# Graph attention with a pre-norm on eight cores: another order of the head and of units 0 to 4, weights in longer runs, and eight more low planes on GpSimd

## The chip, the cores and the metric

The kernel runs on the 8 cores of one Trainium2 chip. Each core works alone on its own 512 of the 4096 rows of the output; nothing passes between cores. The metric is the device time of the slowest core in microseconds (us), as a median over runs.

## The reference, cut to what matters

```python
def layernorm(x):                       # no scale, no shift, eps 1e-5
    return (x - mean(x)) / sqrt(var(x) + 1e-5)

h = maximum(layernorm(x), 0)            # x: 4096 x 512, fp32
q = h @ W_q.T + b_q
k = h @ W_k.T + b_k
v = h @ W_v.T + b_v
z = (q @ k.T) / sqrt(512) * adj         # adj: 4096 x 4096, mostly zeros
z = where(z == 0, -10000, z)
out = x + relu(softmax(z, axis=1) @ v)
```

## The kernel before, in words

**What is computed.** With M = W_q^T W_k the scores are h M h^T and two edge terms from the biases, so that keys are the rows h themselves. A core makes M, projects its own 512 rows through it (g), scores g against all 4096 rows of h, and weighs h (not v) with the softmax; W_v comes last. Each fp32 operand is split into a high and a low fp16 plane; a product is three fp16 matmuls (high-high, low-high, high-low: `HI_LO`).

**Tiles and units.** h is 32 tiles of 128 rows (tile t). Eight tiles are a group (1024 keys), four tiles are half a group. A core has four blocks of 128 queries. A unit n (0 to 15) is group n // 4 with query block n % 4. For a unit TensorE does two score halves, `score(n, 0)` and `score(n, 1)` (12 matmuls each, into one of five z banks, line 460), and one `weigh(n)` (24 matmuls into an o bank, line 473). VectorE takes each score half out of its bank and multiplies it by adj (`evacuate`, L790), finds mask, maximum and exponent bias for the whole unit (`find_mask` L798, `find_max` L804, `find_exp_bias` L810 and L812; together `find_bias`), ScalarE makes the exponentials (`exp`, L639) and their high plane (`high_p`, L650), VectorE the low plane (`low_p`, L817), and a DMA transpose puts both planes into pT (`turn_p`, issued on L307), which `weigh` reads. `add_o` adds the result into o_sum.

**Making a tile of h.** VectorE: `row_stats(t)` (L741), then for four tiles `moments(b)` (L748 to L751, L734). GpSimd: `roots(b)`, 13 small dependent operations on 128x4 (L386 to L394) for the four reciprocal roots. ScalarE: `rectify(t)` (L602 or L605) into one of the four buffers r_buf and `high_h(t)` (L615 or L617). The low plane is `low_h(t)`: up to tile 15 on VectorE (L763, which also multiplies by the root), from tile `POOL_LOW_FROM` = 16 on GpSimd (L398; there ScalarE applies the root in `rectify`, which then waits for the roots). Last a DMA transpose into hT (`turn_h(t)`, L298). `score(n, half)` waits for the four transposes of its half: tiles 8 to 11 for `score(4, 0)`, 12 to 15 for `score(4, 1)`, 16 to 19 and 20 to 23 for `score(8, 0)` and `score(8, 1)`.

**What sets the order.** Everything is written out by hand, one list for each engine; an engine waits at the first instruction whose semaphore is not there. SyncE (SP) issues every DMA from one queue: the weights, x, adj, and all transposes.
- SP, head: slices 0 and 1 of W_k and W_q (256 KB each, a slice is 128 consecutive rows), b, four DMAs for x tiles 0 to 3, x tiles 4 to 7, slices 2 and 3, adj 0, x tiles 8 to 11, then `turn_h(0)` to `turn_h(3)`. Later `turn_h(8), turn_p(0), adj 4, turn_h(9), turn_p(1), turn_h(10), turn_h(11), adj 5, turn_p(2), turn_h(12..15)`, and from unit 4 for each n: `turn_p(n-1)`, adj n+2, the tiles of `LOW_IN[n]`.
- TensorE, head: for each weight slice e four fp32 products `product_m(e, d)` (L419) and two one-column `edge_row` (L428); then the total of the squares (L520), a broadcast (L524), four 1x1 transposes of an edge row (L528), and `project_g` (L442), first for the left 256 columns.
- TensorE, units: `score(0,0), score(1,0)`, the right half of `project_g`, `score(0,1), score(1,1)`, units 2 and 3, `weigh(0), weigh(1)`; from unit 4 `score(n,0), score(n,1), weigh(n-2)`.
- VectorE: `row_stats(12..15)` and `moments(3)` stand ahead of `evacuate(0, 1)`. `low_h(8)` to `low_h(15)` stand between the units 0 to 4; the last two, 14 and 15, stand behind `evacuate(4, 0)`.

Of the kernel before, what the change touches and what calls it, by code (L numbers as in the profile page):

```python
# [58 lines left out]
POOL_LOW_FROM = 16  # L59
# [3 lines left out]
def adj_preln_attention(nc, x, adj_t, wq, bq, wk, bk, wv_t, bv, out):  # L63
    ctx = ExitStack()
    with ctx:
# [114 lines left out]
        wq_loaded = [sem(f"wq_loaded{e}") for e in range(KC)]  # L180
        wk_loaded = [sem(f"wk_loaded{e}") for e in range(KC)]
        b_loaded = [sem(f"b_loaded{j}") for j in range(2)]
        x_first_loaded = [sem(f"x_first_loaded{t}") for t in range(QUAD)]
# [83 lines left out]
        def _(sp):  # L267
# [3 lines left out]
            def load_w(e):  # L271
                sp.dma_start(wk_all[:, e, :], wk[e * P:(e + 1) * P, :]).then_inc(wk_loaded[e], 16)
                sp.dma_start(wq_all[:, e, :], wq[e * P:(e + 1) * P, :]).then_inc(wq_loaded[e], 16)

            def load_first_x(t):
                sp.dma_start(h_all[:, t, :], x_quads[0][:, t, :]).then_inc(x_first_loaded[t], 16)
# [38 lines left out]
            for t in range(QUAD):  # L315
                load_first_x(t)
            load_x(1)
            load_w(2)
            load_w(3)
# [14 lines left out]
            turn_h(8)  # L334
            turn_p(0)
            load_adj(4)
            turn_h(9)
            turn_p(1)
            turn_h(10)
            turn_h(11)  # L340
            load_adj(5)
            turn_p(2)
# [24 lines left out]
        @block_ctx.gpsimd  # L367
        def _(pool):
            gp = nc.gpsimd
            gp.memset(zeros[:, :], 0.0).then_inc(zeros_ready, 1)  # L370
            gp.memset(ident[:, :], 0.0).then_inc(ident_zero, 1)
            pool.wait_ge(ident_zero, 1)
            gp.affine_select(out=ident[:, :], in_=ident[:, :], compare_op=ALU.not_equal, fill=1.0,
                             base=0, pattern=[[-1, P]], channel_multiplier=1).then_inc(ident_ready, 1)
            gp.memset(ones[:, :], 1.0).then_inc(ones_ready, 1)

            def roots(b):
                tiles = ROOTS[b]
                span = slice(tiles[0], tiles[-1] + 1)
                r, done = rstd[:, span], POOL_ROOT_OPS * b  # L380
                pool.wait_ge(guess_ready, 3 * b + 3)
                for i in range(3):
                    at = done + 4 * i
                    if i:
                        pool.wait_ge(root_seq, at)
                    gp.tensor_tensor(newton[:, span], r, r, ALU.mult).then_inc(root_seq, 1)  # L386
                    pool.wait_ge(root_seq, at + 1)
                    gp.tensor_tensor(newton[:, span], newton[:, span], var_eps[:, span], ALU.mult).then_inc(root_seq, 1)
                    pool.wait_ge(root_seq, at + 2)
                    gp.tensor_scalar(newton[:, span], newton[:, span], -0.5, 1.5, ALU.mult, ALU.add).then_inc(root_seq, 1)  # L390
                    pool.wait_ge(root_seq, at + 3)
                    root = gp.tensor_tensor(r, newton[:, span], r, ALU.mult).then_inc(root_seq, 1)
                pool.wait_ge(root_seq, done + POOL_ROOT_OPS)
                gp.tensor_tensor(shift[:, span], neg_mean[:, span], r, ALU.mult).then_inc(rstd_ready, 1)  # L394

            def low_h(t):
                pool.wait_ge(h_hi_ready, t + 1)
                gp.tensor_tensor(h_pair[:, t, LO, :], r_of(t), h_pair[:, t, HI, :], ALU.subtract).then_inc(pool_lo_ready, 1)  # L398

            for b in range(5):  # L400
                roots(b)
            for t in range(16, 19):
# [12 lines left out]
        def _(pe):  # L415
            def product_m(e, d):
                pe.wait_ge(wk_loaded[e], 16)
                pe.wait_ge(wq_loaded[e], 16)
                mm = pe.matmul(m_bank[d][:, :], wq_all[:, e, d * P:(d + 1) * P], wk_all[:, e, :],  # L419
                               start=(e == 0), stop=(e == KC - 1))  # L420
                if e == KC - 1:
                    mm.then_inc(m_ready, 1)

            def edge_row(bank, w, w_loaded, j, e):

                pe.wait_ge(w_loaded[e], 16)
# [88 lines left out]
            product_m(KC - 1, 0)  # L515
            edge_row(u_bank, wq_all, wq_loaded, 1, KC - 1)
# [3 lines left out]
            pe.matmul(total_bank, ones[:, :], scalar_part[:, :], start=True, stop=True).then_inc(total_ready, 1)  # L520
            product_m(KC - 1, 1)
            product_m(KC - 1, 2)
            pe.wait_ge(row_copied, 2)
            pe.matmul(u_bank[:, :], ones[0:1, :], edge_rows[0:1, 1, :], start=True, stop=True).then_inc(u_row_ready, 1)  # L524
            product_m(KC - 1, 3)
# [3 lines left out]
            mm.then_inc(edge_ready, 1)  # L529
            pe.wait_ge(moved[0][0], 16 * QUAD)  # L530
# [20 lines left out]
            for n in range(QT, UNITS):  # L551
                score(n, 0)
                score(n, 1)
# [4 lines left out]
                if n < UNITS - 1:  # L558
                    weigh(n - 2)
# [20 lines left out]
        def _(act):  # L580
            sc = nc.scalar

            def square(i, w, loaded, j, e):
                act.wait_ge(loaded[e], 16)
# [8 lines left out]
            def rectify(t):  # L593
# [3 lines left out]
                elif t >= 3 * QUAD:  # L597
                    act.wait_ge(h_lo_ready, t - R_BUFS + 1)
# [68 lines left out]
            squares_of(2)  # L667
            rectify(0)
            rectify(2)
            squares_of(3)  # L670
# [28 lines left out]
            for t in range(12, 14):  # L699
# [30 lines left out]
        def _(dve):  # L730
# [181 lines left out]
            for k in range(KC):  # L912
                low_m(k)
# [134 lines left out]
```

## Time and profile before

| | us |
|---|---|
| three runs | 244.73, 281.29, 246.13; median 246.13 |
| profiled execution, its time | 243.94 |
| its span, slowest core (core 1) | 242.1 |
| spans of the eight cores | 238.5 to 242.1 |
| TensorE busy in the span | 224.2 (93%) |
| VectorE, ScalarE, GpSimd busy | 155.6, 105.7, 52.0 |

The profile shows one execution. "Idle before" is the time an engine stood still ahead of an instruction, with what ended it. The granted clock of TensorE is 1.00 at its full level (2.4 GHz) and 0.50 at the lower (1.2 GHz). All times below are from the start of the span of core 1.

### The profile page before, as it was taken

How to read it: one execution, taken by the hardware profiler on the slowest of the kernel's cores; microseconds unless marked ns; L12 is line 12 of the kernel's file. 1: busy time of each engine (PE TensorE's matmuls, PEld its weight loads, DVE VectorE, ACT ScalarE, POOL GpSimd, SP SyncE). 2: the span in 40 equal slices, each digit the busy share in tenths (PEclk: the TensorE clock that was granted, in tenths of full speed). 3: DMA queues.
4: the chain of work that ended last, by engine and by line, in shares of the span. 5: the costliest groups of instructions: out<-in, count | busy, mean ns of one | idle time of the engine just before them, and what ended most of it. 6: DMA issues, size and time to landing. Idle time of an engine off the chain costs nothing.

```text
span 242.1 us, 3127 instructions; the slowest of 8 cores (238.5 to 242.1 us)
## 1 busy us (share of the span) xinstructions
PE 224.2 (93%) x1042; PEld 106.2 (44%) x1042; DVE 155.6 (64%) x326; ACT 105.7 (44%) x181; POOL 52.0 (21%) x128
## 2 busy tenths in 40 slices
PE   8979999999779459999998999999999999889993
PEld 6222375754334114444443444444444444345672
DVE  0196296869998306887879578585294966662643
ACT  4227765273798001366764483293816404050000
POOL 1037000137100000357552542653000000000000
PEclk9999979999999967999999999999999999999999
DMA  6998999992589999189999659649565446413201
GB/s 154 194 371 268 197 334 194 328 332 87 104 217 181 194 170 241 21 165 113 204 205 209 173 99 223 121 135 173 122 106 138 107 89 171 87 27 59 83 37 56
DMA packets 73951, 39.26 MB, mean 162 GB/s; under 512 B 68048, under 2 KB 68304, under 8 KB 72912
## 3 DMA queue, kind: packets, MB, share of 16 engines
q1 hardware_dynamic: 73936, 39.07, 71.0%
q8 instruction: 8, 0.13, 0.3%
q14 instruction: 7, 0.06, 0.2%
HBM read 21.24 MB, written 1.05 MB: 92 GB/s over the span
## 4 chain that ended last, share of the span: by engine, by line
PE 56%; DVE 5%; DMA 5%; issue 2%; SPq 2%; ACT 2%; POOL 0%; ACTq 0%; DVEq 0%
PE o_bank L473 26%; PE z_bank L460 24%; PE z_bank L499 4%; DMA hT<-h_all 3%; DMA pT<-p_pair 2%; SPq L298 2%; DVE s_buf L804 1%; PE z_bank L473 1%; ACT r_buf L605 1%; DVE s_buf L790 1%; PE ht_bank L487 1%; DVE mask L798 1%; DVE h_all L763 1%; POOL h_all L398 0%; DVE r_buf L872 0%
## 5 line engine op out<-in xcount | busy, mean ns | idle before, releaser
L460 PE MATMUL z_bank<-hT,g_pair 128*128 128x512 f16 x384 | 88.5, 387 | 7.5 <-DMA hT<-h_all 7.5
L473 PE MATMUL o_bank<-h_all,pT 128*128 128x512 f16 (+1 forms) x384 | 83.4, 373 | 2.8 <-DMA pT<-p_pair 2.8
L460 PEld LDWEIGHTS z_bank<-hT,g_pair 128*128 128x128 f16 x384 | 37.7, 99 | 55.4 <-issue 11.2
L473 PEld LDWEIGHTS o_bank<-h_all,pT 128*128 128x128 f16 x384 | 37.6, 98 | 46.1 <-DMA pT<-p_pair 3.8
L639 ACT ACTIVATE s_buf<-s_buf,exp_bias,kappa 128x1024 f32<-128x1024 f32 x16 | 19.8, 1240 | 64.8 <-DVE neg_exp_bias L812 64.8
L790 DVE SCALAR_TENSOR_TENSOR s_buf<-z_bank,q_bias,adj_buf 128x512 f32<-128x512 f32 x32 | 23.7, 747 | 34.8 <-PE z_bank L460 34.5
L386 POOL TENSOR_TENSOR newton<-rstd 128x4 f32<-128x4 f32 x24 | 9.3, 387 | 90.4 <-DVE rstd L734 89.2
L741 DVE BATCH_NORM_STATS2 stats<-h_all 128x6 f32<-128x512 f32 x32 | 20.2, 680 | 11.9 <-DMA h_all<-x 11.7
L398 POOL TENSOR_TENSOR h_all<-r_buf,h_all 128x512 f16<-128x512 f32 x16 | 20.4, 1279 | 16.8 <-ACT h_all L617 16.8
L817 DVE TENSOR_TENSOR p_pair<-s_buf,p_pair 128x1024 f16<-128x1024 f32 x16 | 19.5, 1219 | 6.3 <-ACT p_pair L650 6.3
L605 ACT ACTIVATE r_buf<-h_all,shift,rstd 128x512 f32<-128x512 f32 x16 | 12.9, 809 | 18.0 <-POOL shift L394 18.0
L419 PE MATMUL z_bank<-hT 128*128 128x512 f32 x32 | 16.5, 623 | 1.3 <-DMA hT<-wq 1.3
L804 DVE CUSTOM_DVE_ANT_0 s_buf<-s_buf,mask,z_max 128x1024 f32<-128x1024 f32 x12 | 17.2, 1430 | 0.4
L650 ACT CAST p_pair<-s_buf 128x1024 f16<-128x1024 f32 x16 | 16.7, 1045 | 0.5
L798 DVE TENSOR_SCALAR mask<-s_buf,masked_z 128x1024 f32<-128x1024 f32 x16 | 13.0, 811 | 0.5
L617 ACT CAST h_all<-r_buf 128x512 f16<-128x512 f32 x16 | 9.9, 618 | 1.4
L831 DVE SCALAR_TENSOR_TENSOR o_sum<-o_sum,fade,o_bank 128x512 f32<-128x512 f32 (+1 forms) x12 | 8.6, 718 | 2.7 <-PE o_bank L473 2.7
L499 PE MATMUL z_bank<-wv_pair,o_pair 128*128 128x512 f16 (+1 forms) x48 | 9.9, 352 | 0.3 <-issue 0.3
L419 PEld LDWEIGHTS z_bank<-hT 128*128 128x128 f32 x32 | 5.2, 190 | 11.3 <-issue 9.2
L657 ACT ACTIVATE o_pair<-ht_bank 128x512 f16<-128x512 f32 (+1 forms) x4 | 2.2, 538 | 16.3 <-PE ht_bank L487 16.3
L587 ACT ACTIVATE pT<-hT 128x512 f32<-128x512 f32 x8 | 5.0, 622 | 9.1 <-DMA hT<-wk 8.7
L763 DVE SCALAR_TENSOR_TENSOR h_all<-r_buf,rstd,h_all 128x512 f16<-128x512 f32 x12 | 8.4, 744 | 0.4 <-ACT h_all L615 0.4
(108 smaller groups left out, 186.1 us busy)
## 6 DMA issues: line engine op xcount, KB each, us to landing
adj_buf<-adj_t SPq DMA_DIRECT2D x16, 512.0 KB, 5.0
h_all<-x SPq DMA_DIRECT2D x7, 1024.0 KB, 9.9
hT<-wk SPq DMA_DIRECT2D x4, 256.0 KB, 6.9
hT<-wq SPq DMA_DIRECT2D x4, 256.0 KB, 7.3
h_all<-x SPq DMA_DIRECT2D x4, 256.0 KB, 8.3
wv_all<-wv_t SPq DMA_DIRECT2D x1, 1024.0 KB, 8.6
wv_all<-x SPq DMA_DIRECT2D x1, 1024.0 KB, 6.5
out<-wv_all SPq DMA_DIRECT2D x3, 256.0 KB, 2.4
```

The source lines that it names most:

```text
L398: gp.tensor_tensor(h_pair[:, t, LO, :], r_of(t), h_pair[:, t, HI, :], ALU.subtract).then_inc(pool_lo_ready, 1)
L419: mm = pe.matmul(m_bank[d][:, :], wq_all[:, e, d * P:(d + 1) * P], wk_all[:, e, :], start=(e == 0), stop=(e == KC - 1))
L460: mm = pe.matmul(z_bank[i % Z_BANKS][:, :], g_pair[:, b, k, c * P:(c + 1) * P], hT[:, k_group % 2, half, a, k, :], start=(k == 0 and m == ...
L473: mm = pe.matmul(bank[:, cols], pT[n % 2][:, b, j, :], h_pair[:, GROUP_TILES * k_group + j, a, cols], start=(j == 0 and m == 0), stop=(j = ...
L499: mm = pe.matmul(y_bank[n][:, cols], o_pair[c % 2][:, a, k, :], wv_pair[:, b, k, cols], start=(k == 0 and m == 0), stop=(k == KC - 1 and m ...
L639: sc.activation(s_buf[n % S_BUFS][:, :], s_buf[n % S_BUFS][:, :], ACT.Exp, bias=exp_bias[:, n:n + 1], scale=kappa[:, 0:1], accum_out=p_sum ...
L650: sc.copy(p_pair[n % 2][:, 0, :], s_buf[n % S_BUFS][:, :]).then_inc(p_hi_ready, 1)
L741: v.bn_stats(stats[:, t, :], h_all[:, t, :]).then_inc(stats_ready, 1)
L790: v.scalar_tensor_tensor(out=s_buf[n % S_BUFS][:, cols], in0=z_bank[i % Z_BANKS][:, :], scalar=q_bias[:, n % QT:n % QT + 1], in1=adj_buf[n ...
L798: v.tensor_scalar(mask[:, :], s_buf[n % S_BUFS][:, :], 0.0, masked_z[:, 0:1], ALU.is_equal, ALU.mult).then_inc(mask_ready, 1)
L804: v.tensor_tensor_reduce(out=s, in0=s, in1=mask[:, :], scale=1.0, scalar=LOWEST if n < QT else z_max[:, n - QT:n - QT + 1], op0=ALU.add, o ...
L817: v.tensor_tensor(p_pair[n % 2][:, 1, :], s_buf[n % S_BUFS][:, :], p_pair[n % 2][:, 0, :], ALU.subtract).then_inc(p_lo_ready, 1)
```

## The change

The weights come in two pieces instead of four: piece 0 is every fourth row (2 KB runs, 8 KB apart), piece 1 is the three rows between (6 KB runs), 768 KB for each matrix, and both stand ahead of x. x tiles 0 to 3 come in two DMAs instead of four. Low planes of tiles 8 to 15 move from VectorE to GpSimd. TensorE's total comes ahead of the last products, the 1x1 transposes ahead of the broadcast; `weigh(2)` goes between `score(4,0)` and `score(4,1)`. The other lists follow. The diff, cut:

```diff
-POOL_LOW_FROM = 16
+POOL_LOW_FROM = 8
@@ sync
+            wk_rows = wk.rearrange("(p e) d -> p e d", e=KC)
+            wq_rows = wq.rearrange("(p e) d -> p e d", e=KC)
+            def load_w(i):
+                es = slice(0, 1) if i == 0 else slice(1, KC)
+                sp.dma_start(wk_all[:, es, :], wk_rows[:, es, :]).then_inc(wk_loaded[i], 16)
+                sp.dma_start(wq_all[:, es, :], wq_rows[:, es, :]).then_inc(wq_loaded[i], 16)
+            def load_first_x(i):
+                ts = slice(2 * i, 2 * i + 2)
+                sp.dma_start(h_all[:, ts, :], x_quads[0][:, ts, :]).then_inc(x_first_loaded[i], 16)
             load_w(1)
-            for t in range(QUAD):
-                load_first_x(t)
+            load_first_x(0)
+            load_first_x(1)
             load_x(1)
-            load_w(2)
-            load_w(3)
             load_adj(0)
...
             load_adj(3)
-            turn_h(8)
             turn_p(0)
             load_adj(4)
-            turn_h(9)
+            turn_h(8)
             turn_p(1)
-            turn_h(10)
-            turn_h(11)
             load_adj(5)
+            for t in range(9, 12):
+                turn_h(t)
             turn_p(2)
@@ gpsimd
-            for b in range(5):
+            for b in range(3):
                 roots(b)
+            low_h(8)
+            low_h(9)
+            roots(3)
+            for t in range(10, 16):
+                low_h(t)
+            roots(4)
@@ tensor
             edge_row(w_row_bank, wk_all, wk_loaded, 0, KC - 1)
-            product_m(KC - 1, 0)
-            edge_row(u_bank, wq_all, wq_loaded, 1, KC - 1)
...
             pe.matmul(total_bank, ...)
+            product_m(KC - 1, 0)
+            edge_row(u_bank, wq_all, wq_loaded, 1, KC - 1)
             product_m(KC - 1, 1)
             product_m(KC - 1, 2)
-            pe.wait_ge(row_copied, 2)
-            pe.matmul(u_bank[:, :], ...)
-            product_m(KC - 1, 3)
+            pe.wait_ge(row_copied, 1)
             pe.wait_ge(factors_ready, 1)
             for d in range(KC):
                 mm = pe.matmul(w_bank[:, d:d + 1], ...)
             mm.then_inc(edge_ready, 1)
+            pe.wait_ge(row_copied, 2)
+            pe.matmul(u_bank[:, :], ...)
+            product_m(KC - 1, 3)
...
             for n in range(QT, UNITS):
                 score(n, 0)
+                if n == QT:
+                    weigh(n - 2)
                 score(n, 1)
...
-                if n < UNITS - 1:
+                if QT < n < UNITS - 1:
                     weigh(n - 2)
@@ scalar
+            squares_of(3)
             rectify(0)
             rectify(2)
-            squares_of(3)
...
-            for t in range(QUAD, 2 * QUAD):
-                rectify(t)
             act.wait_ge(scale_ready, 1)
             for k in range(KC):
                 high_m(k)
+                rectify(QUAD + k)
...
-            for t in range(12, 14):
+            for t in range(12, 16):
                 rectify(t)
                 high_h(t)
             exp(3)
             high_p(3)
-            for t in range(14, 16):
-                rectify(t)
-                high_h(t)
@@ vector
-            for t in range(QUAD, 2 * QUAD):
-                row_stats(t)
-            moments(1)
...
+            for t in range(QUAD, 2 * QUAD):
+                row_stats(t)
             for t in range(QUAD):
                 low_h(t)
+            moments(1)
...
-            for k in range(KC):
-                low_m(k)
+            low_m(0)
+            low_m(1)
+            low_m(2)
...
             dot_u(0)
-            dot_u(1)
-            for t in range(QUAD, 2 * QUAD):
-                low_h(t)
+            low_m(3)
+            for c in range(1, QT):
+                dot_u(c)
+            low_h(QUAD)
             for c in range(KC):
                 low_g(0, c)
-            dot_u(2)
-            dot_u(3)
+            for t in range(QUAD + 1, 2 * QUAD):
+                low_h(t)
...
-            for t in range(12, 16):
-                row_stats(t)
-            moments(3)
             evacuate(0, 1)
             find_bias(0)
-            low_h(8)
             evacuate(1, 1)
             find_bias(1)
             low_p(0)
+            row_stats(12)
+            low_p(1)
+            for t in range(13, 16):
+                row_stats(t)
+            moments(3)
             evacuate(2, 0)
             evacuate(2, 1)
-            low_h(9)
             find_bias(2)
-            low_p(1)
-            low_h(10)
-            low_h(11)
+            low_p(2)
             evacuate(3, 0)
             evacuate(3, 1)
             find_bias(3)
-            low_p(2)
-            low_h(12)
-            low_h(13)
             add_o(0)
             low_p(3)
 
             for n in range(QT, UNITS):
                 evacuate(n, 0)
-                if n == QT:
-                    low_h(14)
-                    low_h(15)
                 evacuate(n, 1)
```

`b_q` and `b_k` are laid out to match the rows of the weight pieces.

## Rows read from the trace of the kernel before

**Rows 1.** TensorE's waits over the span: total, times, longest
```profile
PE z_bank L460 <- DMA hT<-h_all: 7.5, 2, 6.3
PE o_bank L473 <- DMA pT<-p_pair: 2.8, 2, 2.7
PE z_bank L419 <- DMA hT<-wq: 1.3, 1, 1.3
```

**Rows 2.** Chain that ended last, around `score(4, 1)`: start us, us, what
```profile
81.45 0.75 DVE s_buf L790
82.20 1.33 DVE h_all L763 x2
83.53 0.57 SPq L298
84.11 0.04 issue
84.15 3.37 DMA hT<-h_all
87.52 0.14 issue
87.66 5.28 PE z_bank L460 x12
```

**Rows 3.** Windows: per engine busy us (instructions); then PEclk, DMA share, GB/s
```profile
78.00:84.00 6.00, 3.32 (x16) 1.29 (x14) 2.07 (x3) 0.81 (x2) 0.00 (x0) 1.00 0.98 214
84.00:90.00 6.00, 2.35 (x6) 0.87 (x7) 0.00 (x0) 0.00 (x0) 0.00 (x0) 0.70 1.00 182
```

**Rows 4.** The same chain later, at `score(8, 1)`
```profile
130.00 3.06 DMA hT<-h_all
133.07 0.14 issue
133.21 2.75 PE z_bank L460 x12
```

**Rows 5.** Timeline of TensorE, head
```profile
17.44 1.10 PE L419 MATMUL z_bank<-hT 128*128 128x512 f32 x2 [1.27 <-DMA hT<-wq]
30.54 1.05 PE L528 MATMUL o_bank<-ones,p_pair 1*128 1x1 f32 x8
31.52 1.84 PE L442 MATMUL o_bank<-hT,o_sum 128*128 128x256 f16 x9
49.47 15.70 PE L460 MATMUL z_bank<-hT,g_pair 128*128 128x512 f16 x72
```

**Rows 6.** Windows of SP alone: PEclk, DMA share, GB/s
```profile
2.00:4.00 2.00, 1.00 0.85 247
8.00:10.00 2.00, 1.00 0.82 94
10.00:12.00 2.00, 1.00 0.99 371
32.00:34.00 2.00, 0.50 1.04 336
```

**Rows 7.** Timeline of VectorE, units 0 to 3
```profile
51.77 2.46 DVE L741 BATCH_NORM_STATS2 stats<-h_all 128x6 f32<-128x512 f32 x4
54.89 0.74 DVE L790 SCALAR_TENSOR_TENSOR s_buf<-z_bank,q_bias,adj_buf 128x512 f32<-128x512 f32 x1
61.72 1.21 DVE L817 TENSOR_TENSOR p_pair<-s_buf,p_pair 128x1024 f16<-128x1024 f32 x1
```

**Rows 8.** Timeline of GpSimd: in `roots(3)`, and two `low_h`
```profile
55.91 0.57 POOL L392 TENSOR_TENSOR rstd<-newton,rstd 128x4 f32<-128x4 f32 x1
56.56 1.18 POOL L386 TENSOR_TENSOR newton<-rstd 128x4 f32<-128x4 f32 x1
115.47 1.15 POOL L398 TENSOR_TENSOR h_all<-r_buf,h_all 128x512 f16<-128x512 f32 x1
```

**Rows 9.** Timeline of VectorE: three of the `find_max`
```profile
56.46 1.22 DVE L804 CUSTOM_DVE_ANT_0 s_buf<-s_buf,mask 128x1024 f32<-128x1024 f32 x1
94.54 1.28 DVE L804 CUSTOM_DVE_ANT_0 s_buf<-s_buf,mask,z_max 128x1024 f32<-128x1024 f32 x1
115.49 2.21 DVE L804 CUSTOM_DVE_ANT_0 s_buf<-s_buf,mask,z_max 128x1024 f32<-128x1024 f32 x1
```

**Rows 10.** Timeline of SP: issues of transposes
```profile
63.01 1.99 SPq L307 DMA_TRANSPOSE pT<-p_pair  x1
75.39 3.81 SPq L307 DMA_TRANSPOSE pT<-p_pair  x1
79.24 6.22 SPq L298 DMA_TRANSPOSE hT<-h_all  x4
```

**Rows 11.** DMA issues by line: median us to landing
```profile
hT<-h_all SPq DMA_TRANSPOSE x32, 3.4
pT<-p_pair SPq DMA_TRANSPOSE x16, 4.5
```

More of the change, by code:

```diff
@@ L178, in adj_preln_attention @@
         turns_of_o = [(c, range(KC), ht_bank) for c in range(QT - 1)] + [(QT - 1, range(0, 2), ht_bank), (QT - 1, range(2, KC), o_bank[0])]
-        wq_loaded = [sem(f"wq_loaded{e}") for e in range(KC)]
-        wk_loaded = [sem(f"wk_loaded{e}") for e in range(KC)]
+        wq_loaded = [sem(f"wq_loaded{i}") for i in range(2)]
+        wk_loaded = [sem(f"wk_loaded{i}") for i in range(2)]
         b_loaded = [sem(f"b_loaded{j}") for j in range(2)]
-        x_first_loaded = [sem(f"x_first_loaded{t}") for t in range(QUAD)]
+        x_first_loaded = [sem(f"x_first_loaded{t}") for t in range(2)]
         x_loaded = [sem(f"x_loaded{g}") for g in range(QUADS)]
@@ L269, in _ @@
             out_rows = out.rearrange("(p t) d -> p t d", t=QT)
[L271 to L276, printed above, removed]
+            wk_rows = wk.rearrange("(p e) d -> p e d", e=KC)
[7 more added lines that the diff above has]
+                sp.dma_start(h_all[:, ts, :], x_quads[0][:, ts, :]).then_inc(x_first_loaded[i], 16)
             def load_x(g):
@@ L416, in product_m @@
             def product_m(e, d):
-                pe.wait_ge(wk_loaded[e], 16)
-                pe.wait_ge(wq_loaded[e], 16)
+                pe.wait_ge(wk_loaded[min(e, 1)], 16)
+                pe.wait_ge(wq_loaded[min(e, 1)], 16)
                 mm = pe.matmul(m_bank[d][:, :], wq_all[:, e, d * P:(d + 1) * P], wk_all[:, e, :],
@@ L424, in edge_row @@
             def edge_row(bank, w, w_loaded, j, e):
-                pe.wait_ge(w_loaded[e], 16)
+                pe.wait_ge(w_loaded[min(e, 1)], 16)
                 pe.wait_ge(b_loaded[j], 16)
@@ L520, in _ @@
             pe.matmul(total_bank, ones[:, :], scalar_part[:, :], start=True, stop=True).then_inc(total_ready, 1)
+            product_m(KC - 1, 0)
+            edge_row(u_bank, wq_all, wq_loaded, 1, KC - 1)
             product_m(KC - 1, 1)
             product_m(KC - 1, 2)
-            pe.wait_ge(row_copied, 2)
-            pe.matmul(u_bank[:, :], ones[0:1, :], edge_rows[0:1, 1, :], start=True, stop=True).then_inc(u_row_ready, 1)
-            product_m(KC - 1, 3)
+            pe.wait_ge(row_copied, 1)
             pe.wait_ge(factors_ready, 1)
@@ L529, in _ @@
             mm.then_inc(edge_ready, 1)
+            pe.wait_ge(row_copied, 2)
+            pe.matmul(u_bank[:, :], ones[0:1, :], edge_rows[0:1, 1, :], start=True, stop=True).then_inc(u_row_ready, 1)
+            product_m(KC - 1, 3)
             pe.wait_ge(moved[0][0], 16 * QUAD)
@@ L583, in square @@
             def square(i, w, loaded, j, e):
-                act.wait_ge(loaded[e], 16)
+                act.wait_ge(loaded[min(e, 1)], 16)
                 if i >= 4:
@@ L596, in rectify @@
                     act.wait_ge(pool_lo_ready, t - R_BUFS - POOL_LOW_FROM + 1)
-                elif t >= 3 * QUAD:
-                    act.wait_ge(h_lo_ready, t - R_BUFS + 1)
                 elif t >= 2 * QUAD:
@@ L737, in row_stats @@
                 if t < QUAD:
-                    dve.wait_ge(x_first_loaded[t], 16)
+                    dve.wait_ge(x_first_loaded[t // 2], 16)
                 elif t % QUAD == 0:
@@ L1026 @@
     x, adj = given["x"], given["adj"]
-    shared = {"wq": given["L0_gnn_W_q"], "bq": given["L0_gnn_b_q"].reshape(KC, P).T,
-              "wk": given["L0_gnn_W_k"], "bk": given["L0_gnn_b_k"].reshape(KC, P).T,
+    shared = {"wq": given["L0_gnn_W_q"], "bq": given["L0_gnn_b_q"].reshape(P, KC),
+              "wk": given["L0_gnn_W_k"], "bk": given["L0_gnn_b_k"].reshape(P, KC),
               "wv_t": given["L0_gnn_W_v"].T, "bv": given["L0_gnn_b_v"]}
```

## The prediction

> **What bounds the kernel now.** I read the waits of TensorE first, because it is busy for 93% of the span: an edit is worth what it removes from TensorE's idle time or from time at its lower clock. The idle time is short and in few places [rows 1]: 7.5 us for tiles of h, 6.3 of it at once, 2.8 us for a transposed pT, 1.3 us for W_q. From 133.21 us on the trace shows no wait of `score` or `weigh`, so what TensorE gains or loses ahead of `score(8, 1)` passes whole to the end.
>
> The chain of waits shows what ends the long one [rows 2]. TensorE has done `score(4, 0)` at 81.3; VectorE takes it out (81.45), then makes the low planes 14 and 15 (82.20 to 83.53), SP issues their transposes, the last lands at 87.52, and `score(4, 1)` starts at 87.66. The windows show a second loss [rows 3]: the granted clock is 0.70 over 84 to 90 us. The 12 matmuls of `score(4, 1)` take 5.28 us [rows 2], those of `score(8, 1)` 2.75 [rows 4] with the last one's tail. The hole therefore costs 6.3 us of idleness and about 2.7 of half clock, and `score(4, 1)` ends at 92.9. The other wait for tiles is small, but it matters here: `score(8, 1)` starts at 133.21 when its tiles land at 133.07 [rows 4], 40.3 us after `score(4, 1)` ended; TensorE alone would have needed some 39.1.
>
> **The head.** TensorE stands still for 1.3 us before it starts slice 2 [rows 5]. Both weights ahead of x removes that wait if 1.5 MB land in the some 6 us that slice 0 takes (six fp32 matmuls of 0.95 us each): 5.7 us are left. At 371 GB/s, seen for x runs [rows 6], it takes 4.2 us. So -1.3. Against it stands piece 0. Before, the first 0.5 MB were contiguous blocks and moved at 247 GB/s; now they are 2 KB runs 8 KB apart. The trace has this pattern in the first x tile: 94 GB/s for two microseconds, then 371 for the following tiles of the same pattern [rows 6]. At 94 GB/s the 0.52 MB take 5.6 us instead of 2.1, at 371 nothing is lost: bounds 0 and +3.5. I take +1.3, nearer to the fast row because only the first of four such DMAs was slow. x lands later, by the 1 MB that now goes ahead of it (2.8 us at 371) less what longer runs save; its transposes had some 1 to 2 us in hand before `project_g` at 31.52 [rows 5], and the squares and low planes are moved forward. Head: 0, bounds -1.3 and +2.2.
>
> At 32 to 34 us the clock is 0.50 [rows 6], right behind the 1x1 transposes at 30.54 and through the first 18 matmuls of `project_g`; that costs about 1.6 us. The transposes now stand ahead of a broadcast and a full fp32 product. Whether the fall goes no row tells; I take 0, bounds -1.6 and +1.6 (it lasts as long again, if TensorE has to wait for x there).
>
> The later lists of the head (`moments(1)`, `low_m`, `dot_u`, `low_h(5..7)` behind `low_g`) run beside `project_g` and `score(0, 0)`. `turn_h(7)` starts near 43 or 44, lands 3.4 later [rows 11], and the first reader, `score(0, 1)`, is at 49.47 [rows 5]: cover 2 us, cost nothing.
>
> **Units 0 to 3, VectorE.** Before, `row_stats(12..15)` and `moments(3)` stood ahead of `evacuate(0, 1)` (51.77 to 54.89, 3.1 us) [rows 7], though the bank was full at 52.1 (49.47 plus a half score of 2.6). Now it is taken at 52.1. Unit's bias: evacuate 0.66, mask 0.78, maximum 1.27, bias 0.25, about 3.0 us. `exp` and `high_p` 2.4. Clean, this gives biases at 55.1 and 58.1. But GpSimd now makes low planes 8 and 9 at the same time.
>
> **What GpSimd costs.** The rows show that the two get in each other's way: a step of `roots` that takes 0.20 us takes 1.18 while `find_max` runs from 56.46, 0.57 while `find_mask` runs [rows 8, 9]; and `find_max`, 1.22 to 1.28 alone, takes 2.21 when `low_h` starts at 115.47 just ahead of it [rows 8, 9]. So each of the eight moved planes takes 0.67 us from VectorE and puts 1.16 on GpSimd, and can hold a mask, a maximum or a `low_p` by up to 0.95. (The Trainium skill, SBUF — State Buffer, Who interferes with whom, says that VectorE and GpSimd share a port pair as an exclusive lock, when VectorE reads two SBUF inputs or runs a 2-port mode; the trace agrees: 2.21 against 1.28. By that rule alone eight holds would cost 7.6 us, more than the 5.4 that VectorE gives away.) I take 1.1 us for the two holds possible in unit 0 (bounds 0 and 1.9), and about 1.2 for tiles 10 to 12.
>
> Step by step then: bias of unit 0 at 56.2, of unit 1 at 59.2; `low_p(0)` ends 60.4 (before 62.9 [rows 7]), one `row_stats`, `low_p(1)` ends 62.8 (exp and high plane from 59.2 hold it to 61.7), three `row_stats` and moments to 65.4, both halves of unit 2 to 66.8, bias 69.2, `low_p(2)` 72.4 to 73.6 (71.6 without the hold by plane 10). GpSimd: `roots(3)` stands ahead of planes 10 to 15 and cannot start before 65.4; 3.9 us alone, 6.7 beside mask and maximum as before; I take 5.8, so 71.2. Plane 10 to 72.4, plane 11 to 74.8, planes 12 to 15 at ScalarE's pace of 1.42 and with two holds: 76.0, 78.0, 80.4, 81.6 (clean: 15 at 78.7).
>
> SP: `turn_h(10)` 72.4, `turn_h(11)` 74.85, `turn_p(2)` 76.1 to 78.1 or 79.9 (issue 1.99 in an empty queue, 3.81 in a full one), then four issues of 1.3 to 1.55 [rows 10]: the last starts at 82.0 to 84.6 and lands 3.4 later [rows 11], at 85.4 to 88.
>
> TensorE: units 2 and 3 end at 65.2 as before. `weigh(0)` follows at 65.3 (pT lands 4.9 after `low_p(0)`): the wait of 2.7 [rows 1] goes. `weigh(1)`: `turn_p(1)` is issued behind `turn_p(0)`, adj 4 and `turn_h(8)` at 64.8, lands at 69.3 to 70.8, so 70.5 to 75.7. `score(4, 0)` waits for tile 11: 74.85 + 3.4 = 78.2, a new wait of 2.5, ends 80.8. `weigh(2)` waits for its pT (76.1 + 4.5 to 6 = 80.6 to 82.1): 81.2 to 86.4. `score(4, 1)` finds tile 15 about then: 86.6 to 89.2. Before it ended at 92.9: **-3.7**. Bounds: with no hold and an empty queue TensorE runs through from 65.2, 10.4 + 2.6 + 5.2 + 2.6, and ends at 85.9 (-7.0); with every hold and a full queue it ends at 91.3 (-1.6).
>
> **Where the gain can stop.** `weigh(2)` out of the way saves TensorE another 5.2 us up to `score(8, 1)`, but that is not what `score(8, 1)` waits for. Its tiles come by a chain that starts with `evacuate(4, 1)`: bias, four `row_stats`, moments 4, roots 4, tiles 16 to 18, exp 5, tile 19, roots 5, tile 20, exp 6, tiles 21 to 23, transposes. It took 40.3 us. A wait of VectorE for `score(5, 1)` in it goes (-1.0 at most); a mask and a maximum of unit 5 now fall on roots 4 (+1.8 at most). I take 0. TensorE, which arrives at about 36 us (33.7 of its own work and one or two us more for pT 5, held by the DMA of b_v), waits 4 to 5 us there. So the ending follows the end of `score(4, 1)`, and no more. Behind it nothing changes.
>
> **Sum.** Head 0, clock in the head 0, `score(4, 1)` -3.7, the way to `score(8, 1)` 0: -3.7 us. The profiled execution took 243.94, so 240.2 on its scale. The three values that lie together (243.94, 244.73, 246.13) have the middle 244.7; 281.29 is far off. On that scale: **241.0 us**. A measurement of this kernel can tell about 2%, 4.9 us.
>
> **Rivals.**
> Large gain: the holds between VectorE and GpSimd hardly meet, because `find_mask`, `find_max` and `low_p` fill only half of VectorE's time, the head's wait is really gone and piece 0 comes quickly. Then -5.5 (half way to the bound of -7.0) -1.3 and half of the 1.6 of clock: -7.6, 237.1 us. For it: low planes cost VectorE nothing any more and the queue is emptier. Against it: `roots(3)` ahead of plane 10 puts all six planes behind the moments of unit 2.
>
> Slower: piece 0. If both matrices come at the 94 GB/s of [rows 6], TensorE starts 3.5 us later (+2.2 net in the head), x is later too, TensorE then waits in front of `project_g` and the low clock there lasts twice as long (+1.6); `score(4, 1)` gains only its lower end, -1.6, and the wait at `score(8, 1)`, if it comes to 5 us, lets the clock fall as the hole at 81 did (+2.6). Together +4.8, 249.5 us. It decides from about 1.5 MB/7.7 us, that is, if TensorE's first real product starts later than 7 us. Against it: the following tiles of x, of the same pattern, moved at 371.
>
> Given back: the new wait at `score(8, 1)` takes all. The chain of 40.3 us becomes 42.1 by the holds on roots 4, and the clock falls in that wait (2.6): -3.7 + 1.8 + 2.6 = +0.7, 245.4 us. For it: the hole at 81.3 had the clock fall 5 us after the last matmul. Against: the estimated wait is 4 to 5 us, and 2.7 us at 65.2 had no fall.
>
> **Chances.** Forecast 0.50, large gain 0.28, given back 0.12, slower 0.10. The range leaves out the extremes of the second and third: 236.0 to 246.8. Faster by over 2%: all of the large gain and a quarter of the forecast's own spread, 0.41. Slower by over 2% needs 249.6: over half of the slower case and the tail of the one given back, 0.08. Within: 0.51.
>
> **What would show it.** TensorE's first product at about 6 us instead of 4.5, and no wait for W_q. Half clock near 32 us still there. Waits of some 2.5 us in front of `score(4, 0)`, next to none at `score(4, 1)`, 4 to 5 us at `score(8, 1)` with DMA hT as the releaser; `score(8, 1)` starting near 129.5. `find_mask` and `find_max` rows of over 1.7 us in units 0 to 3. I am wrong if `score(4, 1)` starts before 84 or after 89, if the distance from its end to `score(8, 1)` is not 39 to 42 us, or if a wait longer than 1 us stands behind `score(8, 1)`.

## The result, and the profile after

The changed kernel takes 246.8 us (median of 20 runs, 245.5 to 261.6), the kernel before 246.1 (20 runs). The ratio is 1.0041, 95% interval 1.0022 to 1.0059: no gain, about 1 us lost, where 3.7 us less were forecast. Ratios here and below compare fast executions alone: in a slow one the cores of a die run at a lower clock and the time is some per cent longer, and the profiled execution of e6 below was a slow one. The profiled execution took 246.0 us with a span of 244.2 on core 5, the slowest; core 1 had been the slowest before, with 242.1.

TensorE's waits on core 5: total, times, longest, as in [rows 1].

```profile
PE z_bank L469 <- DMA hT<-h_all: 6.2, 2, 5.6
PE z_bank L428 <- DMA hT<-wq: 3.9, 2, 3.2
PE o_bank L482 <- DMA pT<-p_pair: 2.0, 3, 1.5
```

The reader sees nearly the list of before. One long wait for tiles of h is left; the wait for W_q has grown from 1.3 to 3.9 us. What looks the same is not the same, as the timeline of TensorE on core 5 shows (start, us, engine, line).

```profile
14.59 1.66 PE L428 MATMUL z_bank<-hT 128*128 128x512 f32 x2 [3.21 <-DMA hT<-wq]
...
36.15 2.13 PE L451 MATMUL o_bank<-hT,o_sum 128*128 128x256 f16 x9
...
80.93 2.75 PE L469 MATMUL z_bank<-hT,g_pair 128*128 128x512 f16 x12 [0.60 <-DMA hT<-h_all]
85.14 5.35 PE L482 MATMUL o_bank<-h_all,pT 128*128 128x512 f16 x24 [1.46 <-DMA pT<-p_pair]
90.33 7.93 PE L469 MATMUL z_bank<-hT,g_pair 128*128 128x512 f16 x36
...
124.44 2.75 PE L469 MATMUL z_bank<-hT,g_pair 128*128 128x512 f16 x12
132.80 5.24 PE L469 MATMUL z_bank<-hT,g_pair 128*128 128x512 f16 x12 [5.60 <-DMA hT<-h_all]
```

The second slice of products starts at 14.59 instead of about 10.3, the projection at 36.15 instead of 31.52 [rows 5]. The hole of 6.3 us at `score(4, 1)` is gone: `weigh(2)` runs there from 85.14, and `score(4, 1)` follows at 90.33, at full clock. But `score(8, 1)` now waits 5.60 us where it waited 1.2 before, starts at 132.80 (before 133.21 [rows 4]) and takes 5.24 instead of 2.75. A window of core 5 has the clock beside it, at half (us, PEclk, DMA share, GB/s):

```profile
132.00:136.00 4.00, 0.50 0.83 143
```

The chain of waits on core 5 gives the two ends of that: the second weight piece, issued at 3.07 and landed 11.39 us later, and the end of `score(4, 1)`.

```profile
3.07 11.39 DMA hT<-wq
14.46 0.14 issue
14.59 1.66 PE z_bank L428 x2
...
90.49 2.60 PE z_bank L469 x12
93.09 0.02 issue
93.12 0.76 DVE s_buf L796
...
129.55 3.11 DMA hT<-h_all
132.66 0.14 issue
132.80 5.24 PE z_bank L469 x12
```

So against core 1 of before: head +4.6, from the projection to the end of `score(4, 1)` 56.9 instead of 61.4, that is -4.5, from there to the start of `score(8, 1)` 39.7 instead of 40.3, that is -0.6, half clock in `score(8, 1)` +2.5. The sum is +2.0, and the spans differ by 2.1. In the mean of the eight cores the same four terms are smaller: +2.6, -3.05, -0.05 and +1.95, together +1.45, and the spans differ by 1.5.

The head is not the same on all cores. On five it is piece 0 that is late (first product at 6.2 to 8.9, where the eight cores had 4.3 to 5.4 before), on three piece 1, as here. It is worst on four of eight, and the metric takes the slowest:

| start of the projection, us | core 0 | 1 | 2 | 3 | 4 | 5 | 6 | 7 |
|---|---|---|---|---|---|---|---|---|
| before | 32.3 | 31.5 | 32.6 | 31.5 | 32.0 | 32.1 | 31.7 | 32.4 |
| changed | 31.8 | 36.3 | 36.5 | 33.2 | 33.4 | 36.2 | 36.3 | 33.3 |

The holds between VectorE and GpSimd are there, near their price. VectorE on core 5, units 0 to 3 (the second row, of unit 1, is one that was not held):

```profile
58.15 2.06 DVE L810 CUSTOM_DVE_ANT_0 s_buf<-s_buf,mask 128x1024 f32<-128x1024 f32 x1
62.07 1.23 DVE L810 CUSTOM_DVE_ANT_0 s_buf<-s_buf,mask 128x1024 f32<-128x1024 f32 x1
...
76.19 2.17 DVE L823 TENSOR_TENSOR p_pair<-s_buf,p_pair 128x1024 f16<-128x1024 f32 x1 [2.48 <-ACT p_pair L660]
...
79.72 1.33 DVE L804 TENSOR_SCALAR mask<-s_buf,masked_z 128x1024 f32<-128x1024 f32 x1
81.09 2.06 DVE L810 CUSTOM_DVE_ANT_0 s_buf<-s_buf,mask 128x1024 f32<-128x1024 f32 x1
```

and GpSimd in the same stretch:

```profile
57.95 1.18 POOL L401 TENSOR_TENSOR h_all<-r_buf,h_all 128x512 f16<-128x512 f32 x1 [1.72 <-ACT h_all L627]
59.37 1.86 POOL L401 TENSOR_TENSOR h_all<-r_buf,h_all 128x512 f16<-128x512 f32 x1 [0.24 <-ACT h_all L627]
...
77.66 6.50 POOL L401 TENSOR_TENSOR h_all<-r_buf,h_all 128x512 f16<-128x512 f32 x4 [0.38 <-ACT h_all L627]
```

Two maxima take 2.06 instead of 1.23, a mask 1.33 instead of 0.75, a `low_p` 2.17 instead of 1.23: 3.2 us held in all.

### The profile page after: what moved, and what is told of

Same layout as the page of the kernel before. It is cut to its first block, busy times and chain, and to the rows that moved or that the text cites. A ratio compares the mean times of both kernels' runs of the same rounds, so it can differ in the third digit from the quotient of the medians.

```text
span 244.2 us, 3122 instructions; the slowest of 8 cores (239.6 to 244.2 us)
## 1 busy us (share of the span) xinstructions
PE 225.8 (92%) x1042; PEld 106.2 (43%) x1042; DVE 152.7 (63%) x318; ACT 106.1 (43%) x181; POOL 62.7 (26%) x136
## 4 chain that ended last, share of the span: by engine, by line
PE 63%; DVE 13%; DMA 8%; POOL 6%; ACT 4%; issue 3%; SPq 2%; ACTq 0%
PE z_bank L469 22%; PE o_bank L482 21%; PE z_bank L428 5%; DMA hT<-wq 5%; PE z_bank L508 4%; DVE s_buf L810 3%; DVE stats L747 3%; DMA pT<-p_pair 3%; PE o_bank L451 3%; PE ht_bank L451 2%; POOL h_all L401 2%; DVE s_buf L796 2%; ACT r_buf L615 2%; DVE mask L804 2%; PE ht_bank L437 2%
## 5 line engine op out<-in xcount | busy, mean ns | idle before, releaser
L401 POOL TENSOR_TENSOR h_all<-r_buf,h_all 128x512 f16<-128x512 f32 x24 | 32.1, 1343 | 21.3 <-ACT h_all L627 21.2
L823 DVE TENSOR_TENSOR p_pair<-s_buf,p_pair 128x1024 f16<-128x1024 f32 x16 | 20.5, 1282 | 15.2 <-ACT p_pair L660 15.2
L615 ACT ACTIVATE r_buf<-h_all,shift,rstd 128x512 f32<-128x512 f32 x24 | 19.5, 812 | 20.6 <-POOL shift L397 20.6
L389 POOL TENSOR_TENSOR newton<-rstd 128x4 f32<-128x4 f32 x24 | 8.2, 340 | 77.3 <-DVE rstd L740 76.0
L428 PE MATMUL z_bank<-hT 128*128 128x512 f32 x32 | 17.7, 663 | 3.9 <-DMA hT<-wq 3.9
L810 DVE CUSTOM_DVE_ANT_0 s_buf<-s_buf,mask,z_max 128x1024 f32<-128x1024 f32 x12 | 16.2, 1349 | 0.4
L627 ACT CAST h_all<-r_buf 128x512 f16<-128x512 f32 x24 | 14.9, 620 | 2.1
L787 DVE TENSOR_TENSOR g_pair<-mask,g_pair 128x256 f16<-128x256 f32 x8 | 3.4, 429 | 5.4 <-ACT g_pair L641 5.4
```

What stands on the lines that cost most here:

```text
L615: sc.activation(r_of(t), h_all[:, t, :], ACT.Relu, bias=shift[:, t:t + 1], scale=rstd[:, t:t + 1]).then_inc(r_ready, 1)
L810: v.tensor_tensor_reduce(out=s, in0=s, in1=mask[:, :], scale=1.0, scalar=LOWEST if n < QT else z_max[:, n - QT:n - QT + 1], op0=ALU.add, o ...
L823: v.tensor_tensor(p_pair[n % 2][:, 1, :], s_buf[n % S_BUFS][:, :], p_pair[n % 2][:, 0, :], ALU.subtract).then_inc(p_lo_ready, 1)
```

## The experiments

Each was timed beside the kernel before on the same chip; the ratio is to that kernel, below 1 is faster. e1 to e4 share one chip, e5 to e8 a second, e10 to e12 a third, so between these groups compare ratios and not times. The ratio of e6 rests on three executions.

| run | edit | us | ratio, 95% interval |
|---|---|---|---|
| e1_old_load | changed kernel, loading as before | 244.6 | 0.9992 (0.9965 to 1.0019) |
| e2_new_load_alone | before, loading as changed | 247.9 | 1.0106 (1.0056 to 1.0155) |
| e3_weigh6_between | changed, `weigh(6)` between the halves of unit 8 | 245.2 | 0.9976 (0.9946 to 1.0005) |
| e4_old_load_weigh6 | e1 and e3 | 243.0 | 0.9902 (0.9881 to 0.9923) |
| e5_contiguous_ahead | changed, pieces of contiguous rows, still ahead of x | 243.5 | 0.9967 (0.9934 to 1.0) |
| e6_strided_slices | changed, old order of loading, slices of every fourth row | 248.2 | 1.0138 (1.0072 to 1.0204) |
| e7_weigh2_alone | before, `weigh(2)` between the halves of unit 4 | 244.8 | 1.0045 (1.0019 to 1.0071) |
| e8_gpsimd_low_alone | before, low planes 8 to 15 on GpSimd | 243.9 | 0.9984 (0.9954 to 1.0013) |
| e10_old_load_three | e4 and `weigh(10)` between the halves of unit 12 | 237.8 | 0.9679 (0.9635 to 0.9724) |
| e11_before_three | before, `weigh(2)`, `(6)`, `(10)` so | 240.0 | 0.9772 (0.9721 to 0.9823) |
| e12_contiguous_three | e5 and the same three | 237.7 | 0.9674 (0.9632 to 0.9717) |

**The loading.** Two theories: the late second piece costs the slowest core its 4.6 us (1), or the loading does not matter (2). The first experiment undoes the loading in the changed kernel.

```diff
-            wk_rows = wk.rearrange("(p e) d -> p e d", e=KC)
-                sp.dma_start(wk_all[:, es, :], wk_rows[:, es, :]).then_inc(wk_loaded[i], 16)
+                sp.dma_start(wk_all[:, e, :], wk[e * P:(e + 1) * P, :]).then_inc(wk_loaded[e], 16)
...
             load_x(1)
+            load_w(2)
+            load_w(3)
```

> The changed kernel with the weights and x tiles 0 to 3 loaded as before the change (four contiguous slices, two of them behind x); all else as changed. Theory 1 (the late second weight piece costs the slowest core about 4.6 us in the head, and the units keep what is left): left half of the projection starts at 31 to 32 us on every core, score(4,1) ends at 88 to 89 instead of 92.9 to 93.1, but score(8,1) still waits 5 to 6 us and runs at half clock, so 243 to 244 us where the kernel before has about 246, ratio 0.985 to 0.995. Theory 2 (the loading is not what matters, slow cores are only noise): as the changed kernel, ratio 1.00 to 1.006.

The second puts only the new loading into the kernel before.

> The kernel before with only the new loading (two pieces for each matrix, every fourth row first, both ahead of x, x tiles 0 to 3 in two DMAs). Theory 1: the second slice of products starts at 12 to 15 us on several cores instead of 10.4, the projection starts 2 to 5 us later on the slowest core; ratio 1.010 to 1.02. Theory 2: ratio 0.995 to 1.005.

Measured: e2 loses 1.06%, and the slowest core starts the projection at 37.26. TensorE on its core 5:

```profile
14.53 2.05 PE L422 MATMUL z_bank<-hT 128*128 128x512 f32 x2 [2.77 <-DMA hT<-wq]
37.26 1.22 PE L445 MATMUL o_bank<-hT,o_sum 128*128 128x256 f16 x9
```

e1 comes back to the time of before, not below it. The projection starts at 32.0 to 34.7, earlier than in the changed kernel but not at the 31 to 32 expected, and the gain of the units does not arrive. The waits of TensorE on its slowest core, 3, and the chain there:

```profile
PE z_bank L466 <- DMA hT<-h_all: 8.3, 3, 6.2
PE z_bank L425 <- DMA hT<-wq: 2.1, 1, 2.1
```

```profile
127.77 3.30 DMA hT<-h_all
131.07 0.14 issue
131.21 4.00 PE z_bank L466 x9
```

Theory 1 is right that the loading costs time and that `score(8, 1)` waits 5.7 to 6.7 us at half clock behind it; its number for what is left (0.985 to 0.995) was too hopeful. In the mean of the cores of e1, against the kernel before, the projection starts 1.1 us later, `score(4, 1)` ends 3.4 us sooner after it, the way to `score(8, 1)` takes 0.4 more, and `score(8, 1)` itself 2.3 more: +0.4. Without the new loading the rest of the change, taken together, is worth nothing that can be measured.

Which part of the loading? Two further kernels separate the order from the pattern of rows.

```diff
 # e5: both pieces ahead of x, contiguous rows
+                es, rows = (slice(0, 1), slice(0, P)) if i == 0 else (slice(1, KC), slice(P, DIM))
+                sp.dma_start(wk_all[:, es, :], wk[rows, :].rearrange("(e p) d -> p e d", p=P)).then_inc(wk_loaded[i], 16)
 # e6: old order, four slices, each every fourth row
+                sp.dma_start(wk_all[:, e, :], wk_rows[:, e, :]).then_inc(wk_loaded[e], 16)
```

> The changed kernel, its order and its two pieces kept (both ahead of x), but the rows as before: piece 0 is rows 0 to 127 in one block, piece 1 rows 128 to 511 in 2 KB runs, each partition's three rows 256 KB apart. Theory A (it is the amount ahead of the second product: 1.5 MB do not land in the 6 us that slice 0 lasts): piece 1 still lands at 10 to 14 us, the wait for it is there on four of eight cores, ratio to before 1.002 to 1.006. Theory B (it is the pattern, rows 8 KB apart): piece 1 lands by 10 us on all cores, projection at 30 to 32 us, ratio 0.99 to 0.998.

> The changed kernel with four slices in the old order (two ahead of x, two behind x tile 7), each slice now every fourth row (2 KB runs 8 KB apart). Theory A: as e1_old_load, ratio 0.997 to 1.002, because only 0.5 MB stand between slice 0 and the second product. Theory B: the first slices land 1 to 3 us later than in e1_old_load, ratio 1.004 to 1.012.

e6, with the old order and rows 8 KB apart, is as slow as anything measured here (1.0138, where e1 with the same order has 0.9992, intervals apart); e5, with the new order and contiguous rows, is not slower than e1, and faster than the changed kernel (0.9967 beside 1.0041). So it is the pattern that costs, and not the order: Theory B. Theory A is right in one point: in e5 too the 1.5 MB do not all land in time, and the 30 to 32 us that Theory B expected on all cores did not come. Its core 6 waits for them:

```profile
14.26 2.04 PE L425 MATMUL z_bank<-hT 128*128 128x512 f32 x2 [2.62 <-DMA hT<-wq]
35.28 1.15 PE L448 MATMUL o_bank<-hT,o_sum 128*128 128x256 f16 x9
```

Over the eight cores of e5 the projection starts at 31.0 to 35.3, in e1 at 32.0 to 34.7. Of e6 only the times are used. How often a core is hit shows over all the other profiles: with rows 8 KB apart (changed kernel, e2, e3) the projection starts later than 35 us on 13 of 24 cores, with contiguous rows (the kernel before, e1, e4, e5, e7, e8, e10, e11, e12) on 2 of 72. One thing stays open. With contiguous rows the mean start is 32.0, 32.0, 32.1 and 33.1 in the four kernels with TensorE's head list of before (before, e7, e8, e11), and 33.1 to 33.4 in the five with the changed list (e1, e4, e5, e10, e12). So the new order of the head may itself cost up to 1 us; no run changes it alone.

**What the units gained, and where it went.** `weigh(2)` alone, in the kernel before:

```diff
                 score(n, 0)
+                if n in (QT,):
+                    weigh(n - 2)
                 score(n, 1)
...
-                if n < UNITS - 1:
+                if n < UNITS - 1 and n not in (QT,):
                     weigh(n - 2)
```

> The kernel before with one edit: weigh(2) between score(4,0) and score(4,1). Theory: the 6.3 us hole is filled, the clock does not fall there, score(4,1) starts at 86 to 88 as before and ends 2 us earlier (90 to 91); the distance from its end to the start of score(8,1) stays at 39 to 41 us, so score(8,1) starts 2 us earlier with a wait of 5 us or more, and the half clock behind it takes 2 to 2.6 us back: ratio 0.995 to 1.002. Rival (TensorE's order was what cost): 5 to 7 us less, ratio 0.97 to 0.98.

TensorE on its slowest core, 5:

```profile
82.98 5.35 PE L473 MATMUL o_bank<-h_all,pT 128*128 128x512 f16 x24 [1.63 <-DMA pT<-p_pair]
88.17 7.93 PE L460 MATMUL z_bank<-hT,g_pair 128*128 128x512 f16 x36
...
131.82 4.05 PE L460 MATMUL z_bank<-hT,g_pair 128*128 128x512 f16 x12 [6.40 <-DMA hT<-h_all]
```

The hole is filled with useful work and `score(4, 1)` has the full clock, and yet the kernel is 0.45% slower, a little more than the 0.995 to 1.002 expected. `score(8, 1)` starts 97.5 to 100.0 us after the projection, where it was 97.9 to 101.7 before: taking 5 us of TensorE's work out of the stretch behind `score(4, 1)` does not shorten that distance. The time comes out as a wait of 6.2 to 6.8 us at `score(8, 1)`, and there the clock falls as it did in the first hole: 4.05 to 4.98 instead of 2.75. I had expected `score(4, 1)` to end 2 us earlier, and the distance from there to `score(8, 1)` to stay. In the mean of the cores it ended 1.1 us earlier after the projection, since `weigh(2)` itself waits up to 1.6 for its pT, and the distance grew from 39.8 to 40.6. With 1.85 more for `score(8, 1)` that is +1.6 us, beside the 1.1 measured. Why the distance grew was not followed.

The other half of the units' part alone, low planes 8 to 15 on GpSimd:

```diff
-POOL_LOW_FROM = 16
+POOL_LOW_FROM = 8
...
-            low_h(8)
...
-                if n == QT:
-                    low_h(14)
-                    low_h(15)
```

> The kernel before with only the low planes of tiles 8 to 15 moved to GpSimd (its list as in the change; nothing else reordered). The tiles 14 and 15 no longer wait for score(4,0). Theory: score(4,1) starts 1 to 3 us earlier, mask and maximum of units 0 to 3 are held two to four times by up to 0.95 us; the gain passes to score(8,1) or is lost in its wait: ratio 0.985 to 1.0. Rival (the holds cost more than the moved work gives): 1.005 to 1.015.

TensorE on its core 0:

```profile
80.64 2.75 PE L466 MATMUL z_bank<-hT,g_pair 128*128 128x512 f16 x12
88.15 5.20 PE L466 MATMUL z_bank<-hT,g_pair 128*128 128x512 f16 x12 [4.76 <-DMA hT<-h_all]
```

No difference (0.9984). The wait at `score(4, 1)` is 4.7 to 5.7 instead of 6.3, yet `score(4, 1)` starts no earlier after the projection (53.7 to 56.4, before 54.1 to 56.1). TensorE comes 1.1 us later to `score(4, 0)` in the mean: the waits for pT ahead of it are 2.5 to 3.2 instead of 2.2 to 2.7, and the clock fell behind them on three cores (before on one); this is part of the 1.1, the rest was not followed. The expected 1 to 3 us did not come, and the rival's loss neither.

**Closing the place where it is given back.** If the gain of the units sits in the wait at `score(8, 1)`, then `weigh(6)`, whose pT has landed long before tile 23, must fit there as `weigh(2)` did in unit 4.

```diff
                 score(n, 0)
-                if n == QT:
+                if n in (QT, 2 * QT):
                     weigh(n - 2)
                 score(n, 1)
...
-                if QT < n < UNITS - 1:
+                if n not in (QT, 2 * QT, UNITS - 1):
                     weigh(n - 2)
```

> The changed kernel with weigh(6) put between score(8,0) and score(8,1), as the change did with weigh(2) in unit 4. Theory 1 (the gain of the units is given back in the wait of 5 to 6 us at score(8,1) and the half clock behind it, 2 to 2.5 us more): both go, 246.8 - 7 = 239 to 241 us, ratio to before 0.97 to 0.98. Rival (the chain through VectorE, ScalarE, GpSimd and the DMA queue is late in all of the units 8 to 15, and the wait only moves to the next score): ratio 0.995 to 1.005, a wait of some us in score(9,0) or weigh(7).

> Both edits: the old loading and weigh(6) between the halves of unit 8. If the two losses are independent: the sum of the gains, 246.8 - 3 - 7 = 236 to 238 us, ratio 0.96 to 0.97. If TensorE then runs into the next late chain, 239 to 241.

Both are faster than their partner without the edit (e3 0.9976 beside 1.0041, e4 0.9902 beside 0.9992), by 1.6 and 2.2 us, where 7 were expected. The wait at `score(8, 1)` is gone on all cores of both (0.7 to 1.5 us at `weigh(6)`, for VectorE to empty its bank, take its place on most), but the next one in the same place of unit 12 has appeared. TensorE on core 2 of e4:

```profile
165.35 2.75 PE L466 MATMUL z_bank<-hT,g_pair 128*128 128x512 f16 x12
171.45 4.85 PE L466 MATMUL z_bank<-hT,g_pair 128*128 128x512 f16 x11 [3.34 <-DMA hT<-h_all]
```

`score(12, 1)` waits 3.1 to 3.5 us for the tiles 28 to 31, on all eight cores of both kernels, and on some the clock falls behind it. That is the expectation's rival in part: the wait moved on, only further than "the next score". So 7 us was wrong for both, and the sum in the expectation of e4 with it. The same edit a third time:

```diff
-                if n in (QT, 2 * QT):
+                if n in (QT, 2 * QT, 3 * QT):
                     weigh(n - 2)
```

> e4_old_load_weigh6 with weigh(10) between score(12,0) and score(12,1) as well. In e4 TensorE waited 3.1 to 3.4 us for tiles 28 to 31 at score(12,1), with half clock behind it on some cores. Theory: the same rule holds a third time, that wait and the fall go: 3 to 5 us less than e4, ratio to before 0.970 to 0.98. Rival (the wait moves to weigh(10) or to score(13,0) by its pT or by the banks): ratio 0.985 to 0.992.

> The kernel before with weigh(2), weigh(6), weigh(10) each between the two score halves of units 4, 8, 12, and nothing else. If the rest of the change (order of the units 0 to 3, low planes on GpSimd) is worth its 2 us once nothing is given back: 2 us slower than e10, ratio 0.98 to 0.988. If only TensorE's order matters: as e10.

> e5_contiguous_ahead with the three weigh between the score halves. e5 stood 0.0025 below e1 in ratio, within the intervals: if loading all weights ahead of x in contiguous rows is worth something, 0.5 us less than e10; if not, the same. Ratio to before 0.968 to 0.98.

e10 takes 237.8 us, ratio 0.9679: 5.5 us less than e4 by the ratios, a little more than the 3 to 5 expected, and 3.2% under the kernel before. The waits of TensorE on its slowest core, 2:

```profile
PE o_bank L479 <- DMA pT<-p_pair: 3.0, 3, 1.4
PE z_bank L425 <- DMA hT<-wq: 2.2, 1, 2.2
PE z_bank L466 <- DMA hT<-h_all: 1.5, 1, 1.5
```

and its windows over the units 3 to 12 (PE, PEld, DVE, ACT, POOL, then PEclk):

```profile
74.00:96.00 22.00, 19.31 (x90) 8.46 (x88) 12.98 (x20) 7.88 (x12) 6.55 (x5) 1.00 1.05 204
96.00:140.00 44.00, 42.56 (x197) 18.79 (x196) 34.52 (x73) 23.42 (x37) 26.13 (x49) 1.00 0.81 171
140.00:180.00 40.00, 40.00 (x188) 18.26 (x188) 27.14 (x52) 20.25 (x37) 12.36 (x19) 1.00 0.71 146
```

No wait for tiles is longer than 1.5 us, and the clock is 1.00 in all three. e11 shows how much of this is TensorE's order alone: 0.9772, 5.6 us of the 7.9. The rest of the change (the lists of the head and of units 0 to 3, low planes on GpSimd) is then worth the difference to e10, 0.9% or 2.3 us. The intervals, 0.9635 to 0.9724 and 0.9721 to 0.9823, just touch, but on this one chip the slowest of the six executions of e10 (239.07) is still below the fastest of e11 (239.34). In e1 the same edits stood together with `weigh(2)`, which alone costs 0.45% (e7), and the two made zero; e1 and e7 differ by 0.5%, their intervals touching at 1.0019. So the rest was worth something there too, about half of what it is worth in e10. e12 equals e10: with contiguous rows the order of the weights and x makes no difference.

## Why the prediction was wrong, point by point

- *Head: 0, bounds -1.3 and +2.2.* This is the first step that failed. On the slowest core the head lost 4.6 us, in the mean of the cores 2.6, both past the upper bound. The direction was weighed, but on the wrong piece: I charged the 94 GB/s of the first x tile [rows 6] to piece 0 alone and took for piece 1 the 371 GB/s of x, which gave a gain of 1.3. And I charged what a single core showed, where the slowest of eight counts. The queue's windows on core 5 (us, PEclk, DMA share, GB/s):

```profile
2.00:4.00 2.00, 1.00 0.92 253
4.00:6.00 2.00, 1.00 1.00 70
...
8.00:10.00 2.00, 1.00 1.07 240
10.00:12.00 2.00, 1.00 0.85 208
12.00:14.00 2.00, 1.00 0.87 194
...
16.00:18.00 2.00, 0.50 0.96 377
```

  The first two microseconds move like before here (253 beside 247 GB/s; two other cores have 150 and 155). Then the rate falls, at 4 to 6 us to 46 to 118 GB/s on seven of eight cores, with the DMA engines 0.79 to 1.00 busy; the kernel before has 156 to 238 there on the five cores whose engines are as busy. The rest of piece 1 moves at 194 to 240 GB/s on core 5, not at 371. Where the end of piece 0 is still under way it comes late: the first product starts at 4.9 to 8.9, in the mean 6.2 instead of 4.7, so the +1.3 taken for piece 0 was near as a mean. Where piece 0 was through, piece 1 comes late, and the second slice of products starts at 14.6 to 15.3. Either way TensorE waits 3 to 4 us on the bad cores, and its next products take up to twice their time, as on core 1 with 2.04 us for a product of 1.10:

```profile
8.90 2.04 PE L428 MATMUL z_bank<-hT 128*128 128x512 f32 x2 [4.12 <-DMA hT<-wq]
```

  On core 5 the last window above, behind the wait, shows the clock at 0.50; for core 1 the trace has no record of the clock that early.

  e2 and e6 confirm that rows 8 KB apart cost 1% or more with the pieces ahead of x and with slices in the old order. The bounds of this term should have held a slow piece 1, and a new list of TensorE's head that costs up to 1 us.
- *The clock at 32 us: 0.* It falls on three cores of eight (the left projection takes some 7 us instead of 5.4), before on two. Right.
- *Hold-ups of VectorE and GpSimd.* Priced at up to 0.95 each and found at 0.6 to 0.95, four on core 5, 3.2 us in all. Unit 0 was priced at 1.1 and lost 0.8. Right in kind and near in size.
- *`score(4, 1)` ends 3.7 earlier.* Measured from the start of the projection: 4.5 between the two slowest cores, 3.7 between core 0 and core 0, 3.05 in the mean of the eight. Near, and by other waits: `score(4, 0)` waits 0.6 to 1.2 instead of 2.5, and `weigh(2)` up to 1.8. Counted from the start of the kernel, `score(4, 1)` started at 90.33 on core 5, past the 89 that I had named as a sign of being wrong; that is the head's 4.6 us.
- *From there to `score(8, 1)`: nothing lost or won.* 39.6 to 39.9 over the eight cores, instead of 39.4 to 40.3. Right, and e7 bears out the reason given for it: with TensorE's work moved out of this stretch the distance does not shrink.
- *The wait at `score(8, 1)` of 4 to 5 us leaves the clock alone.* This is the second step that failed. The waits were 5.0 to 6.0 us, and on every core the clock fell behind them: 4.07 to 5.24 us for `score(8, 1)`, 1.3 to 2.5 lost. I had this as the rival "given back", with 2.6 for the clock and 1.8 for the chain; the clock's price was near (1.95 in the mean), and the chain did not grow. The reason against it was a wait of 2.7 us at 65.2 with no fall behind it, read on core 1 alone; on core 0 of the same trace a wait of 2.2 us for pT is followed by a `weigh` at half clock. e1 shows what this step weighs without the new loading: +2.3 in the mean for `score(8, 1)`, most of the 3.4 that the units had gained.
- *Sum.* +4.6 - 4.5 - 0.6 + 2.5 = +2.0 us in the profiled pair. Over the many runs the difference is 1 us; why less than in the profiled pair is not shown. The base was low besides: the forecast started from 244.7 us, and the kernel before takes 246.1.

What stays open: why rows 8 KB apart are slow in those microseconds on some cores and not on core 0 (208 GB/s at 4 to 6 us), whether 2 KB and 6 KB runs differ in it, and what the new order of the head costs alone. Loading the weights from a padded layout was not tried.

## What to carry to other kernels

When several engines hand tiles on, filling a hole of the busiest engine may only move its arrival forward, as it did here; ask which chain sets the next meeting point, and count the distance in that chain's own work. Do the same edit at every such meeting point before judging it: on the kernel before, one place gave +0.45% and three gave -2.3%; the changed kernel with the old loading stood at -0.1% with one, at -1.0% with two and at -3.2% with three. An edit that measures as zero may be hidden by a wait behind it, or by another edit made with it, and show its worth once that is gone, as the rest of the change did (about 2 us in e10 against e11). And a metric of the slowest of eight cores pays for the unluckiest DMA: look at the start of the same stage on all cores.

## What the runs showed of the hardware that was not expected

DMAs of the weights were slower where the rows of one transfer lay 8 KB apart at the start of the program, though some of their runs were longer: 46 to 118 GB/s over two microseconds on seven of eight cores, where the kernel before had 156 to 238 on the cores with engines as busy, and 1.0138 (e6) beside 0.9992 (e1) in the whole time. A wait of 5.0 to 6.8 us of TensorE was followed by half clock on every core of the changed kernel, e1 and e7 (1.3 to 2.5 us lost each time); waits of 3.1 to 3.5 us in e3 and e4 were followed by it on nine cores of sixteen (4.2 to 5.3 us for `score(12, 1)` there, 2.75 elsewhere).
